# GRU scan: the reset product of the next step is summed in two parts, and the state scan moves behind the new term

## What was changed

The new state is z*h + (1-z)*c, so the next R product is the sum of a product with z*h and one with (1-z)*c. The kernel after runs both: 20 matmuls on z*h (`kept`, whose split is new work for VectorE) behind the C product, and 20 on the new term (`fresh`, formed and split by VectorE when tanh is done). The scan and the split of the state follow; they feed the Z product and r*h. The Z and C seeds move ahead of their own products. GpSimd subtracts for inputs that it copied in the step before, ahead of the next copy.

```diff
             def product(g, i, parts, ready_s, n, done):
...
-                        if ready_s is not None:
-                            pe.wait_ge(ready_s[part], n + 1)
+                        pe.wait_ge(ready_s[part], n + 1)
...
-                    hp = [upper_h(u % RH), upper(hleft[0][:, i]), upper(hleft[1][:, i])]
-                    product(R, i, hp, hp_ready, n, r_done)
-                    product(Z, i, hp, None, n, z_done)
+                    product(R, i, [upper(fresh[:, i]), upper(fleft[0][:, i]), upper(fleft[1][:, i])], fp_ready, n, r_done)
+                    seed(Z, n, u)
+                    product(Z, i, [upper_h(u % RH), upper(hleft[0][:, i]), upper(hleft[1][:, i])], hp_ready, n, z_done)
+                    seed(C, n, u)
                     product(C, i, [upper(rh[:, i]), upper(rleft[0][:, i]), upper(rleft[1][:, i])], rp_ready, n, c_done)
-
-                    seed(n + 1, (u + 1) % STEPS)
+                    seed(R, n + 1, (u + 1) % STEPS)
+                    product(R, 1 - i, [upper_kept(i), upper(kleft[0][:, i]), upper(kleft[1][:, i])], kp_ready, n, None)
...
                     v.tensor_tensor(feed[:, i, :, 2], z[:, i], now_h, ALU.mult).then_inc(kept, 1)
+                    split(feed[:, i, :, 2], upper_kept(i), kleft, i, kp_ready, n + 1)
                     dve.wait_ge(c_ready, n + 1)
-                    dve.wait_ge(kept, n + 1)
+                    v.scalar_tensor_tensor(out=fresh[:, o], in0=feed[:, i, :, 0], scalar=t.wh_down[:, 0:1], in1=weigh[:, i, :, 2],
+                                           op0=ALU.mult, op1=ALU.mult).then_inc(fp_ready[0], 1)
+                    split(fresh[:, o], upper(fresh[:, o]), fleft, o, fp_ready, n + 2)
                     dve.wait_ge(copied, n + 1)
                     v.tensor_tensor_scan(h[:, nxt].rearrange("p w o -> p (w o)"), weigh[:, i].rearrange("p w o -> p (w o)"),
                                          feed[:, i].rearrange("p w o -> p (w o)"), 0.0, ALU.mult, ALU.add).then_inc(h_full, 1)
...
                 g.tensor_copy(now[0][:, slot], gates[:, :, :, :, slices(step, 1, 1)].rearrange("p g m b o -> p g (m b o)")).then_inc(np_ready[0], 1)
+
+            def split_inputs(step, slot):
+
                 for k in range(1, PARTS):
                     pool.wait_ge(np_ready[k - 1], step + 1)
...
+                    split_inputs(n + AHEAD - 1, (u + AHEAD - 1) % STEPS)
                     copy_inputs(n + AHEAD, (u + AHEAD) % STEPS)
```

More of the change, by code:

```diff
@@ L2129, in gru_scan @@
         rleft = [sb(f"rleft{i}", [P, 2, W]) for i in range(2)]
+        fresh = sb("fresh", [P, 2, W])
+        fleft = [sb(f"fleft{i}", [P, 2, W]) for i in range(2)]
+        kleft = [sb(f"kleft{i}", [P, 2, W]) for i in range(2)]
         ident = sb("identb", [P, P], BF16)
@@ L2142, in gru_scan @@
         rp_ready = [t.sem(f"gs_rp{i}") for i in range(PARTS)]
+        fp_ready = [t.sem(f"gs_fp{i}") for i in range(PARTS)]
+        kp_ready = [kept] + [t.sem(f"gs_kp{i}") for i in range(1, PARTS)]
         np_ready = [t.sem(f"gs_np{i}") for i in range(PARTS - 1)] + [in_copied]
@@ L2148, in upper, with upper_kept @@
             return a.bitcast(BF16)[:, 1:2 * W:2]
+        def upper_kept(i):
+            return feed[:, i].rearrange("p w o -> p (w o)").bitcast(BF16)[:, 5:6 * W:6]
         def upper_h(slot):
@@ L2155, in _, with seed @@
         def _(pe):
[L2156 to L2161, removed]
+            def seed(g, step, slot):
+                if g == R:
+                    pe.wait_ge(in_copied, step + 1)
+                for k in range(PARTS):
+                    nc.tensor.matmul(bank[g][slot % 2][:], ident[:], upper(now[k][:, slot, g]),
+                                     start=k == 0, stop=False, skip_group_check=True)
             def product(g, i, parts, ready_s, n, done):
@@ L2173, in product @@
                                                     parts[hpart][:, k * B:k * B + B], start=False,
-                                                    stop=((hpart, wpart) == TERMS[-1] and k == 1 and m == 1),
+                                                    stop=(done is not None and (hpart, wpart) == TERMS[-1] and k == 1 and m == 1),
                                                     skip_group_check=True)
-                last.then_inc(done, 1)
+                if done is not None:
+                    last.then_inc(done, 1)
             pe.wait_ge(ident_b, 1)
-            seed(0, 0)
+            seed(R, 0, 0)
             with pe.Fori(0, S // STEPS) as it:
@@ L2213, in _ @@
             v.memset(h[:, 0], 0.0).then_inc(h_full, 1)
+            v.memset(fresh[:, 0], 0.0).then_inc(fp_ready[0], 1)
             for i in range(2):
                 v.memset(hleft[i][:, 0], 0.0).then_inc(hp_ready[i + 1], 1)
+                v.memset(fleft[i][:, 0], 0.0).then_inc(fp_ready[i + 1], 1)
             dve.wait_ge(weigh_zeroed, 1)
@@ L2259, in _ @@
                 copy_inputs(step, step)
+            for step in range(AHEAD - 1):
+                split_inputs(step, step)
             with pool.Fori(0, S // STEPS) as it:
```

## The program it belongs to

```python
def step(h, inp):
    xz_t, xr_t, xc_t = inp
    z = jax.nn.sigmoid(xz_t + h @ Wwz.T + bwz)
    r = jax.nn.sigmoid(xr_t + h @ Wwr.T + bwr)
    c = jnp.tanh(xc_t + h * r @ Ww.T + bw)
    h_new = z * h + (1.0 - z) * c
    return (h_new, h_new)
h0 = jnp.zeros((b_, h_dim), x.dtype)
_, hs = jax.lax.scan(step, h0, (xz, xr, xc))
```

## Baseline

| | |
|---|---|
| median of 3 runs | 2198.34 us (2198.21 to 2202.84) |
| profiled execution, its own time | 2199.99 us |
| its span | 2198.2 us |
| stretch 1500 to 1756 us (inside the scan loop): PE busy | 217.91 of 256 us |
| same stretch: DVE, ACT, POOL busy | 133.43, 64.69, 94.41 us |
| same stretch: granted TensorE clock | 0.50 |

### Its profile

How to read it: one execution, slowest core, us unless ns; L and a number is a source line. 1 busy time by engine, 2 the same in 40 slices (tenths; PEclk the granted TensorE clock), 3 DMA queues, 4 the chain that set the end, 5 groups by cost and what they waited for, 6 DMA issues and landing times. The chain is left out here.

```text
span 2198.2 us, 62694 instructions
## 1 busy us (share of the span) xinstructions
PE 1423.2 (65%) x23110; PEld 1179.4 (54%) x23110; DVE 1197.9 (54%) x3651; ACT 699.8 (32%) x2620; POOL 718.2 (33%) x1508
## 2 busy tenths in 40 slices
PE   0899315165515522699634997888888888888452
PEld 0566204121503311699614995677777777777332
DVE  1455763278225575477546665455555555555573
ACT  1555401132212410344342774322222222222431
POOL 4333222265130023455411222333333333333210
PEclk9999757599757755899856997655555555555565
DMA  5800016101710030599400000000000000000001
GB/s 106 310 1 1 1 26 184 39 0 41 236 29 1 0 153 25 166 323 322 166 3 1 1 1 1 1 0 0 0 0 0 0 0 0 0 0 0 1 0 39
DMA packets 116415, 119.58 MB, mean 54 GB/s; under 512 B 31197, under 2 KB 93218, under 8 KB 116274
## 3 DMA queue, kind: packets, MB, share of 16 engines
q1 hardware_dynamic: 88562, 98.64, 14.3%
q10 hardware_dynamic: 21120, 10.49, 1.6%
q0 software_dynamic: 6656, 9.55, 1.5%
HBM read 87.93 MB, written 34.87 MB: 56 GB/s over the span
## 5 line engine op out<-in xcount | busy, mean ns | idle before, releaser
L2264 POOL COPY r_states<-gs_h 128x16 f32 x256 | 54.3, 212 | 370.9 <-DVE gs_h L2240 370.9
L2255 POOL TENSOR_TENSOR gs_now<-gs_now 128x48 f32<-128x48 f32 x518 | 139.3, 269 | 41.1
L2172 PE MATMUL gs_r<-gs_h,r_wh 128*128 128x8 bf16 x2048 | 97.8, 174 | 84.1 <-DVE gs_h L2240 84.1
L2233 DVE TENSOR_TENSOR gs_rh<-gs_r,gs_h 128x16 f32<-128x16 f32 x256 | 68.6, 268 | 150.4 <-ACT gs_r L2200 150.4
L2240 DVE TENSOR_TENSOR_SCAN gs_h<-gs_weigh,gs_feed 128x48 f32<-128x48 f32 x256 | 66.0, 258 | 127.9 <-ACT gs_feed L2205 127.9
L2200 ACT ACTIVATE gs_r<-gs_r 128x16 f32<-128x16 f32 x256 | 47.1, 184 | 276.5 <-PE gs_r L2172 276.5
L2172 PEld LDWEIGHTS gs_r<-gs_h,r_wh 128*128 128x128 f16 x2048 | 74.8, 105 | 107.3 <-DVE gs_h L2240 107.3
L1501 POOL DMA_INDIRECT expert_rows<-e_yb,e_xb x96 | 95.4, 993 | 94.9 <-DVE e_yb L1636 92.6
L2172 PE MATMUL gs_c<-gs_rleft,r_wh 128*128 128x8 bf16 x3072 | 118.0, 168 | 0.0
L2172 PE MATMUL gs_r<-gs_hleft,r_wh 128*128 128x8 bf16 x3072 | 117.9, 168 | 0.0
L2172 PE MATMUL gs_z<-gs_hleft,r_wh 128*128 128x8 bf16 x3072 | 117.8, 168 | 0.0
(11 more groups left out here) (534 smaller groups left out, 3983.6 us busy)
## 6 DMA issues: line engine op xcount, KB each, us to landing
f_w<-in_experts_W_dram SPq DMA_DIRECT2D x96, 512.0 KB, 5.0
ex_xb<-sorted_in SPq DMA_DIRECT2D x40, 256.0 KB, 4.9
sorted_out<-ex_yb ACTq DMA_DIRECT2D x40, 256.0 KB, 5.1
tagged_in<-blank SPq DMA_DIRECT2D x12, 528.0 KB, 10.8
e_xb<-tagged_in SPq DMA_DIRECT2D x96, 66.0 KB, 4.5
sorted_in<-zeros SPq DMA_DIRECT2D x12, 512.0 KB, 8.4
f_rows<-expert_rows SPq DMA_DIRECT2D x8, 256.0 KB, 5.2
expert_rows<-e_yb,e_xb POOLq DMA_INDIRECT x96, 5.0
```

Source lines behind the costliest of these rows:

```text
L2172: last = nc.tensor.matmul(bank[g][i][:, m * B:m * B + B], t.wh_parts[wpart][:, g, k, m * P:m * P + P], parts[hpart][:, k * B:k * B + B], s ...
L2233: v.tensor_tensor(rh[:, i], r[:, i], now_h, ALU.mult).then_inc(rp_ready[0], 1)
L2255: g.tensor_tensor(now[k][:, slot].rearrange("p g w -> p (g w)"), full, full.bitcast(BF16)[:, 1:6 * W:2], ALU.subtract).then_inc(np_ready[k ...
L2264: g.tensor_copy(states[:, :, :, bass.ds(n, 1)].rearrange("p k b o -> p (k b o)"), h[:, (u + 1) % RH, :, 2]).then_inc(copied, 1)
```

## Measured

Run time stayed within half a per cent, up by 0.26%.

| | before | after |
|---|---|---|
| median of 9 runs each, taken together | 2201.27 us | 2206.88 us |
| ratio, 95% interval | | 1.0026 (1.0015 to 1.0036) |
| profiled execution, its span | 2198.2 us | 2205.1 us |
| scan loop, start of its first to start of its last scan (255 steps) | 649.94 us | 653.49 us |

The kernel after is slower, by a quarter of a per cent. The loop accounts for 3.55 us of the 6.9 us between the two spans. The rest lies ahead of the loop's first scan, 2.7 us of it ahead of the GRU's first matmul (1361.3 us of the span before, 1363.9 after), where the code is the same: in six kernels of this study whose code up to this layer is the same, the main product of an earlier layer (the expert layer) already starts anywhere from 897.7 to 902.3 us of the span. Differences of a few us outside the loop therefore say nothing about the change.

What follows compares the result with a forecast made beforehand. The prediction took one dependent chain per step, not an engine's load, to bound the scan. Replacing the scan on it by a short operation saves 0.07 us x 256 = 18 us, giving 2180 us, between 2160 and 2205.

Steps and rivals of the forecast that it cites:

- a chain of dependent work bounds each step: Scan loop: scan, R product, r*h, C product and tanh in sequence, not an engine's load, set the 2.56 us step.
- TensorE's 20 added matmuls fit: TensorE, each step: 89 matmuls take 2.36 us, just under the new step, so the added ones barely fit.
- The saving summed as 0.07 us x 256 steps = 18 us: Scan loop: each step gets 0.07 us shorter, 18 us over 256 steps, giving 2180 us.
- The scan on the chain replaced by a short operation: Scan's start to R product: one 128x16 VectorE operation, about 0.18 us plus 0.05 to TensorE, cuts 0.31 us to 0.24.
- r*h still held up by GpSimd: VectorE's r*h: GpSimd's later subtractions still overlap it, so nothing counted; freed, 0.28 us falls to 0.18 at best, total about 2163.
- The way to a slower time: r*h's two remainders: GpSimd's later subtractions block each by 0.10 us, 0.13 us more a step, about 2231 us; slower had 0.16.
- The clock: TensorE in the scan loop: kept almost without gaps, it might leave the half clock; a little allowed at the low end.

## Looking back

### Why the prediction was wrong

The cause, first. The kernel after took 2206.88 us against 2201.27 (ratio 1.0026), and its loop 653.49 us against 649.94, because the loop's jump back (from the last instruction of a turn of four steps to the first of the next), free before, now costs about 0.32 us in each of 64 turns, 20 us in all. That eats the 17 us that the shorter steps gained (2.55 us on average to 2.48). Doubling the steps a turn, on all engines, took 9.3 us off the loop of the kernel after, and nothing off that of the kernel before (650.35 against 649.94 us). The rest of the 5.6 us between the two times lies outside the loop, and in the two profiles most of it in layers whose code is the same.

- **That a chain of dependent work bounds each step, and that TensorE's 20 added matmuls fit:** right for three steps in four. The step was predicted at 2.49 us and measured 2.48 to 2.49, though partly by luck, as two points below show. It fits so closely that TensorE (252 of 256 us busy, from 218) keeps almost no idle time, and VectorE (218, from 133) no wait that the profile lists but those at the jump.
- **The saving summed as 0.07 us x 256 steps = 18 us:** this is the step that failed. It took one traced step for all 256, and so put the jump back at nothing. The fourth step of a turn holds the jump, which did not show before because VectorE sat idle 0.58 us before r*h and TensorE 0.42 us before the R product (the reset gate's) in every step, at the very places where they jump. The change filled both places, and the fourth step takes 2.81 us. With the jump back once in eight steps on TensorE alone the loop gained nothing; on VectorE alone, 3.5 us. A step in which only VectorE jumps is 0.32 us longer than the short ones, one in which only TensorE jumps 0.21, and one with both 0.32: VectorE's jump ends last and TensorE's lies in its shadow. Of the 27 us between forecast and measured time the jumps are 20; the loop's start alone came 3.4 us later, and the kernel before, too, was 2.9 us slower over nine runs than in the three that the forecast set out from.
- **The scan on the chain replaced by a short operation, 0.31 to 0.24 us up to the R product:** mis-sized. The new term, (1-z)*c, takes 0.24 us by itself, not the 0.18 of a plain 128x16 product, so 0.29 to TensorE: 0.02 saved, not 0.07.
- **r*h still held up by GpSimd, nothing counted for it:** wrong the other way. It is still held up, but less: r*h fell from 0.28 to 0.21 us, and the way from R product to C product from 1.29 to 1.23, which is TensorE's queue (predicted 1.22). That this unforeseen 0.06 and the 0.02 at the new term come to about the 0.07 of the sum is luck.
- **The way to a slower time, GpSimd's subtractions holding r*h's remainders:** it did not happen; both remainders took 0.175 us throughout. The time came out slower by another way.
- **The clock:** the low end allowed for a faster TensorE clock. The granted clock stayed at 0.50, the 1.2 GHz level, though the engine was almost never idle.

What the change would have gained by its smallest part, the prediction did not price. GpSimd's new order alone, on the kernel before, took 2181.81 us (ratio 0.9912): r*h is hardly held up any more (0.18 to 0.19 us) and all 255 steps take 2.46 to 2.47 us. The new sums by themselves bring r*h down to 0.18 to 0.21 us, and the way from R to C is then bounded by TensorE's queue, so the two gains don't add: GpSimd's old order with the new sums made no difference (2206.18 us). Beside GpSimd's order alone, the new sums lose 25.7 us in the loop (653.49 against 627.81): 20 at the jumps, and some 6 in the steps. In each step C waits for the fuller TensorE queue, 1.23 us behind R in place of 1.18, which is 0.05 lost, and the new term wins back 0.02 of it.

### What to carry to other kernels

Idle time of an engine may be hiding the loop's jump back: before filling it with work, look at a whole turn of the loop, not at one step, and see on which instructions each engine's turn begins and ends. Try the parts of a change singly; here the small one (which of GpSimd's operations runs beside the critical VectorE operation) gained 0.9 per cent by itself, and the whole change, which holds it, lost 0.3. When an operation's time has two levels (0.18 and 0.28 us), find out what runs beside the slow ones first.

### What the runs showed of the hardware

- **The jump back of a loop.** On VectorE 0.31 us passed between the last operation of one turn and the first of the next although its input had been ready 0.15 us before it started; on TensorE the same place cost about 0.2 us beyond the usual 0.05. The Trainium skill (Advanced Engine Details and Errata, Control Flow Timing) gives about 108 ns for a compare-and-branch; the waits measured here are two to three times that, and no run shows how much of them is the branch.
- **GpSimd beside VectorE.** In the kernel before, r*h started at 1502.70, just behind a subtraction of GpSimd that ran from 1502.68 to 1502.95, and ended at 1502.98. With GpSimd's subtractions moved ahead of it, and its copy beside it, it took 0.18 to 0.19 us every time; that copy ends early. In the kernel with the new sums and GpSimd's old order, where the copy can end later, r*h took up to 0.205 us beside it and ended 0.03 to 0.04 us after the copy, as it does after a subtraction. The Trainium skill (SBUF — State Buffer, SBUF: two separate sides) says that a VectorE operation with two SBUF inputs and a GpSimd operation that reads SBUF exclude each other, and that the later one blocks until the first is done. The trace agrees where GpSimd comes first, for the subtraction as for the copy. Where the two began within 0.004 us of each other (30 recorded steps of the kernel before), r*h took 0.18 us and the subtraction 0.32 in place of 0.27: longer, but by less than r*h's own time.
- **A three-operand VectorE operation.** The new term (two products, a per-partition scalar among the inputs) took 0.24 us on 128x16, where the plain product takes 0.18.
